# Two semaphores in turn for each of three rows of small indirect transfers

## Chip, cores and metric

One core of a Trainium2 chip. The metric is device time of one execution in microseconds (us), median over runs.

## What is computed

Four graph layers over the same 1250 nodes of 1024 features and the same 21250 edges (10000 both ways and 1250 self loops), each with a residual and a layer norm:

```python
x = layernorm(x + gcn(x, edges, W, b))                 # degree-normalised neighbour sum of x @ W + b
x = layernorm(x + sage2(x, src, dst, ...))             # two layers: h @ W_self + mean_neighbours(h) @ W_neigh + b
x = layernorm(x + gatv2(x, edges, ...))                # 4 heads of 64: softmax over the edges of a node of att . leaky(xl[src] + xr[dst])
x = layernorm(x + gated_rgcn(x, edges, edge_type, ...))# 8 relations: mean of x[src] per (node, relation), @ weight[r], then a gate
```

In the last layer the mean of each relation is the sum over the edges of that type that end in the node, divided by `maximum(count, 1)`.

## The kernel before

One function, `program`, holds a programme for each engine (`tensor`, `vector`, `scalar`, `gpsimd`, `sync`), written out by hand; the order of the lines of a programme is the order of the engine's instructions. Engines meet by semaphores only. `Signal.tick` counts what will increment a semaphore, `Waits.wait_ge` waits for a count and leaves out waits that were already made. A signal made by `landed` is one that DMAs increment when they have landed.

The edges stand in tables of 128 partitions and `ET` = 167 columns, so a transfer for all edges is a row of 167 indirect transfers of 128 elements each, all issued by GpSimd (POOL in the profile). Its programme comes to six such parts in this order:

- `add_counts` (L2300): scatter-adds of counts into the dense table `T0`, each after the previous one on its own one of three tables.
- `share` (L2317): 167 gathers of 4 bytes per edge from `CT` to `cnt[:, 1, t]`, once `ct_out` and VectorE's "cells" are there. All increment `ct_in`.
- `times` (L2329): 167 gathers of 4 bytes per edge from `BD` to `cg[:, t]`, once `bd_out` is there. All increment `cg_in`.
- `put_record` (L2322): 167 scatters of 16 bytes per edge from `rec_i[:, t, :]` into `PT`, with a bounds check, once VectorE has written `rec_i` (L1328) and `PT` is filled (`pt_fill`). All increment `pt_put`.
- gathers of rows of `XL` and `XR` into `gl` and `gr` (L2358), between which `put_logits` scatters 16 bytes per edge into `EM` (L2348), each after the one before it; they begin when `xl_out` is there.
- gathers of `YD` into `yg` (L2402).

In the three rows `share`, `times` and `put_record` no transfer waits for another of its row: the waits stand ahead of the row, and the transfers follow each other as fast as GpSimd issues them.

Each row's result is used once the whole row has landed. `ct_in` is awaited by VectorE ahead of its copy of `cnt[:, 1, :]` into the records (L1326, in the steps of layer 1 that have (2, 2) as their numbers); `cg_in` by VectorE ahead of the maximum over `cg` (L1514); `pt_put` by ScalarE ahead of `high_slab(0)` (L2037) and by SyncE ahead of `load_piece(0)`, which loads `recs_i` from `PT` (L2626 to L2630). Beside the rows TensorE, VectorE, ScalarE and SyncE work on the dense parts of layers 0 and 1: matmuls by the helper at L416 and lines L475 to L517.

Of the kernel before, what the change touches and what calls it, by code (L numbers as in the profile page):

```python
# [64 lines left out]
NPAD = TILES * 128  # L65
# [88 lines left out]
def program(nc, x, xt, src, dst, ety, w0, b0, ws0, wn0, bb0, ws1, wn1, bb1, rmsw, wdown, wl, wr, att, wup, wupt,  # L154
            wslab, wroot, bias, wgx, wgu, bgate, out):
    ctx = ExitStack()
    with ctx:
# [32 lines left out]
        def landed(name):  # L190
            s = Signal(ctx.enter_context(nc.semaphore(name)), 16)
            signals.append(s)
            return s
# [2 lines left out]
        edges, edges_to, t0_fill0, b_in = landed("edges"), landed("edges_to"), landed("t0_fill0"), landed("b_in")  # L196
        paced = [landed(f"paced{i}") for i in range(2)]
        em_fill, t0_add = landed("em_fill"), [landed(f"t0_add{i}") for i in range(3)]
        ct_out, ct_in, pt_fill, pt_put, gi_out = landed("ct_out"), landed("ct_in"), landed("pt_fill"), landed("pt_put"), landed("gi_out")
        recs_in, oh_out = landed("recs_in"), [landed(f"oh_out{i}") for i in range(2)]  # L200
        oh_in, rows_y = [landed(f"oh_in{i}") for i in range(NOH)], [landed(f"rows_y{i}") for i in range(NGB)]
        slab_in, bd_out = [landed(f"slab_in{i}") for i in range(6)], landed("bd_out")
# [1 line left out]
        w_in, t_out = [landed(f"w_in{i}") for i in range(2)], [landed(f"t_out{i}") for i in range(5)]  # L204
# [8 lines left out]
        y_out, x3_out = [landed(f"y_out{i}") for i in range(NYB)], [landed(f"x3_out{i}") for i in range(2)]  # L213
        rows_in, em_put = [landed(f"rows_in{i}") for i in range(NG)], landed("em_put")
        dg_in = landed("dg_in")
        em_in, cg_in = [landed(f"em_in{i}") for i in range(3)], landed("cg_in")
        wu_in, x2_in, bg_in = landed("wu_in"), landed("x2_in"), landed("bg_in")
        sx_in = landed("sx_in")
        late_in, zx_out = [landed(f"late_in{i}") for i in range(NLW)], [landed(f"zx_out{i}") for i in range(NZX)]
# [11 lines left out]
        adr = at("adr", [EP, 2, ET], I32, 10.375)  # L231

        cg = at("cg", [EP, ET], F32, 9)
# [640 lines left out]
        def vector(dve):  # L874
            w = Waits(dve)
# [285 lines left out]
            for i in range(NT):  # L1161
                r, a = ROWS[i], i % NX
# [76 lines left out]
            def edge_places(q, i):  # L1239
# [35 lines left out]
                elif (q, i) == (0, 6):  # L1275
                    dve.memset(blank[:, :, :], 0.0).then_inc(*V.tick())
                    w.wait_ge(*V.now())
                    dve.memset(blank_i[:, :, 0:1], FAR).then_inc(*V.tick())
                    dve.memset(blank[:, :, 1:2], 500.0).then_inc(*V.tick("blank"))
                elif (q, i) == (1, 0):  # L1280
                    w.wait_ge(*P("place"))
                    dve.tensor_copy(btot[:, :], psum.at("place")[:, 16:16 + NT]).then_inc(*V.tick())
                    dve.tensor_copy(offs[:, :], psum.at("place")[:, 0:NT]).then_inc(*psum.taken_out(V, "place"))
                    w.wait_ge(*V.now())
                    dve.tensor_scalar(out=grp[:, :], in0=btot[:, :], scalar1=255.5, scalar2=None, op0=ALU.add).then_inc(*V.tick())
                    whole(grp[:, :], 512.0)
                    dve.tensor_tensor_scan(gend[:, :], grp[:, :], grp[:, :], 0.0, ALU.add, ALU.max).then_inc(*V.tick())
                    w.wait_ge(*V.now())
                    dve.tensor_tensor(gbeg[:, :], gend[:, :], grp[:, :], ALU.subtract).then_inc(*V.tick())
                    w.wait_ge(*V.now())  # L1290
                    dve.scalar_tensor_tensor(out=offs[:, :], in0=gbeg[:, :], scalar=512.0, in1=offs[:, :], op0=ALU.mult,
                                             op1=ALU.add).then_inc(*V.tick())
                    w.wait_ge(*V.now())
                    dve.tensor_tensor(offs[:, 1:NT], offs[:, 1:NT], rank[:, 0:NT - 1, ET - 1], ALU.subtract).then_inc(*V.tick())
                    w.wait_ge(*V.now())
                    dve.tensor_scalar(out=offs[:, :], in0=offs[:, :], scalar1=-1.0, scalar2=None, op0=ALU.add).then_inc(*V.tick())
                elif (q, i) == (1, 1):
                    w.wait_ge(*V.now())
                    dve.tensor_tensor(rank[:, :, :], rank[:, :, :], offs[:, :, None].broadcast_to([EP, NT, ET]), ALU.add).then_inc(
                        *V.tick())  # L1300
                elif (q, i) == (1, 2):
                    w.wait_ge(*V.now())
                    dve.tensor_tensor(rank[:, :, :], rank[:, :, :], member[:, :, :], ALU.mult).then_inc(*V.tick())
                elif (q, i) == (1, 3):
                    w.wait_ge(*V.now())
                    dve.tensor_reduce(out=e_pos[:, :], in_=rank[:, :, :].rearrange("p i t -> p t i"), axis=AX.X, op=ALU.add).then_inc(
                        *V.tick())
                elif (q, i) == (1, 4):
                    w.wait_ge(*V.now())
                    dve.tensor_scalar(out=e_tmp[:, :], in0=e_pos[:, :], scalar1=-63.5, scalar2=None, op0=ALU.add).then_inc(*V.tick())  # L1310
                    whole(e_tmp[:, :], 128.0)
                    dve.tensor_scalar(out=e_tmp[:, :], in0=e_tmp[:, :], scalar1=float(1 - 128 * TILES), scalar2=None,
                                      op0=ALU.mult).then_inc(*V.tick())
                    w.wait_ge(*V.now())
                    dve.scalar_tensor_tensor(out=place[:, :], in0=e_pos[:, :], scalar=float(TILES), in1=e_tmp[:, :], op0=ALU.mult,
                                             op1=ALU.add).then_inc(*V.tick())
                elif (q, i) == (1, 5):
                    dve.tensor_tensor(past[:, :, :], step[0:1, 0:GROUPS, None].broadcast_to([1, GROUPS, NT]),
                                      gend[0:1, None, :].broadcast_to([1, GROUPS, NT]), ALU.is_ge).then_inc(*V.tick())
                    w.wait_ge(*V.now())  # L1320
                    dve.tensor_reduce(out=tile_f[:, :], in_=past[:, :, :], axis=AX.X, op=ALU.add).then_inc(*V.tick())
                    w.wait_ge(*V.now())
                    dve.tensor_scalar(out=tile_i[:, :], in0=tile_f[:, :], scalar1=float(NT - 1), scalar2=float(D), op0=ALU.min,
                                      op1=ALU.mult).then_inc(*V.tick("turns"))
                elif (q, i) == (2, 2):
                    w.wait_ge(*ct_in("ct"))  # L1326
                    w.wait_ge(*V.now())
                    dve.tensor_copy(rec[:, :, 2], cnt[:, 1, :]).then_inc(*V.tick("rec"))  # L1328

# [33 lines left out]
            for layer in range(2):  # L1363
# [5 lines left out]
                for q in range(4):  # L1369
                    for i in range(NT):  # L1370
# [7 lines left out]
                        t = psum.taken_out(V, "hn", layer, q, i)  # L1378
# [99 lines left out]
            for i in range(NT):  # L1478
# [4 lines left out]
                t = psum.taken_out(V, "xlr", i)  # L1483
# [8 lines left out]
            for i0, i1 in ((0, 5), (5, 9), (9, 10)):  # L1492
# [16 lines left out]
                t = V.tick("ed")  # L1509
                for i in range(i0, i1):  # L1510
                    V.at["ed", i] = V.n
                dve.tensor_tensor(ed[0:r, i0:i1, :], ed[0:r, i0:i1, :], dg[0:r, i0:i1, None].broadcast_to([r, m, 4]),
                                  ALU.add).then_inc(*t)
            w.wait_ge(*cg_in("cg"))  # L1514
            dve.tensor_scalar(out=cg[:, :], in0=cg[:, :], scalar1=1.0, scalar2=None, op0=ALU.max).then_inc(*V.tick("cg"))

            for s in (*t_out, *t_in):
# [14 lines left out]
            for b, t0 in enumerate(range(0, ET, NB)):  # L1532
                a, m = b % NG, min(NB, ET - t0)
# [74 lines left out]
            for g, (i, h) in enumerate(heads):  # L1608
                r = ROWS[i]
                if h < 3:  # L1610
                    n = (3 * g + 1) % NPT
# [5 lines left out]
                n = (3 * g + 2) % NPT  # L1617
# [186 lines left out]
        def scalar(act):  # L1804
# [229 lines left out]

            def high_slab(q):
                if q == 0:
                    w.wait_ge(*pt_put("last"))  # L2037
                elif q == 8:
                    w.wait_ge(*P("xlr", 9))
                elif q >= NS:  # L2040
                    w.wait_ge(*P("slab", q - NS))
                w.wait_ge(*slab_w[q % 6](q))
                w.wait_ge(*V("sbw"))
                act.mul(sl[q % NS][:, 0, :], sw[q % 6][:, :], sbw[:, 0, q // 16:q // 16 + 1]).then_inc(*A.tick("slab", q))
# [229 lines left out]
        def gpsimd(pool):  # L2274
# [39 lines left out]
                s.at["last",] = s.n  # L2314

            def share(t):
                pool.indirect_dma_start(  # L2317
                    out=cnt[:, 1, t:t + 1], out_offset=None, in_=CT.rearrange("a b -> (a b)").rearrange("(c d) -> c d", d=1),
                    in_offset=bass.IndirectOffsetOnAxis(ap=adr[:, 1, t:t + 1], axis=0)).then_inc(*ct_in.tick("ct"))

            def put_record(t):
                pool.indirect_dma_start(  # L2322
                    out=PT, out_offset=bass.IndirectOffsetOnAxis(ap=place[:, t:t + 1], axis=0), in_=rec_i[:, t, :],
                    in_offset=None, bounds_check=NPAD - 1, oob_is_err=True).then_inc(*pt_put.tick("last"))

            def times(t):

                w.wait_ge(*bd_out("bd"))
                pool.indirect_dma_start(  # L2329
                    out=cg[:, t:t + 1], out_offset=None, in_=BD.rearrange("a b -> (a b)").rearrange("(c d) -> c d", d=1),  # L2330
                    in_offset=bass.IndirectOffsetOnAxis(ap=adr[:, 0, t:t + 1], axis=0)).then_inc(*cg_in.tick("cg"))

            w.wait_ge(*ct_out("ct"))
            w.wait_ge(*V("cells"))
# [5 lines left out]
            w.wait_ge(*pt_fill("pt"))  # L2340
            for t in range(ET):
                put_record(t)

            def put_logits(t):
                w.wait_ge(*V("ee", t // NB))
# [69 lines left out]
        def sync(sp):  # L2415
# [207 lines left out]
            w.wait_ge(*P("xd", 2, 1))  # L2623
            for s in x2_out:
                w.wait_ge(*s("last"))
            for s in (*t_out, pt_put):  # L2626
                w.wait_ge(*s("last"))
            load_piece(0)
            w.wait_ge(*gi_out("gi"))
# [192 lines left out]
```

## Time and profile before

| | |
|---|---|
| median of 3 runs | 3943.74 us |
| the runs | 3943.74, 3977.79, 3930.79 us |
| profiled execution | 3962.53 us |
| its span | 3960.8 us |
| granted TensorE clock, mean | 0.881 |
| busy: PE, PEld, DVE, ACT, POOL | 78%, 50%, 46%, 27%, 46% of the span |
| DMA | 601.67 MB, mean 152 GB/s |

PE is TensorE's matmuls, PEld its weight loads, DVE VectorE, ACT ScalarE, POOL GpSimd, SP SyncE; POOLq is GpSimd's sequencer. The span is that of one profiled execution. A POOL transfer's duration is the time in which GpSimd makes it, not that until it has landed. "issue" is time in which an engine waited for nothing that the profile shows.

### The profile page before, as it was taken

The page shows a single profiled execution, that of the slowest core. Times are in us where ns is not written, and L with a number is a line of the kernel's source. Part 1 is how long each engine was busy: PE and PEld are TensorE (multiplying, and loading weights), DVE is VectorE, ACT ScalarE, POOL GpSimd, SP SyncE. Part 2 cuts the span into 40 slices and gives each one's busy share as a digit, 9 for nine tenths or more (in the row PEclk, how much of TensorE's full clock was granted, in tenths as well). Part 3 has the DMA queues.
Part 4 walks back from the last instruction along what each step waited for, and adds up shares of the span by engine and source line. Part 5 has one row for each costly group of instructions (what it writes and reads, how often), then busy time and mean ns, then how long its engine had stood idle before and what let it go on. Part 6 is the DMA issues. An engine that isn't in the chain of part 4 may idle for free.

```text
span 3960.8 us, 43345 instructions
## 1 busy us (share of the span) xinstructions
PE 3084.3 (78%) x16713; PEld 1984.6 (50%) x16713; DVE 1837.2 (46%) x3296; ACT 1067.1 (27%) x1341; POOL 1811.4 (46%) x1677
## 2 busy tenths in 40 slices
PE   5899324631699119999999979899989889999978
PEld 4556103520487007899644434334468575533446
DVE  7767104510453002533543433333157553598887
ACT  0123003100311001211322212212166353466654
POOL 3888771077001770000167766666002661266653
PEclk8999657865799559999999999999999899999989
DMA  8456103710243002533455544444245795988852
GB/s 280 92 107 149 30 9 103 288 54 27 78 161 107 2 3 74 172 118 109 138 168 159 171 133 148 132 120 141 76 186 194 293 379 220 328 284 272 303 179 92
DMA packets 278226, 601.67 MB, mean 152 GB/s; under 512 B 87819, under 2 KB 111392, under 8 KB 276641
## 3 DMA queue, kind: packets, MB, share of 16 engines
q1 hardware_dynamic: 97002, 277.17, 20.0%
q0 software_dynamic: 93280, 139.07, 13.0%
q10 hardware_dynamic: 87736, 182.65, 12.8%
q8 instruction: 131, 2.15, 0.2%
q14 instruction: 77, 0.62, 0.1%
HBM read 431.69 MB, written 186.42 MB: 156 GB/s over the span
## 4 chain that ended last, share of the span: by engine, by line
PE 52%; DVE 13%; another core or an unknown queue 11%; issue 10%; DMA 7%; POOL 4%; ACT 3%; SPq 1%; ACTq 0%; DVEq 0%; POOLq 0%
PE ps L416 27%; PE ps L686 5%; PE ps L687 5%; PE ps L688 5%; DVE yp L1729 2%; PE ps L421 2%; DMA yg<-YD,recs_i 1%; POOL EM L2348 1%; DMA vv<-VD 1%; PE ps L771 1%; PE ps L772 1%; PE ps L773 1%; PE ps L812 1%; DVE eqj L907 1%
## 5 line engine op out<-in xcount | busy, mean ns | idle before, releaser
L686 PE MATMUL ps<-sl,x 128*128 128x512 f16 (+1 forms) x1280 | 496.2, 388 | 39.8 <-ACT ue L2081 21.9
L687 PE MATMUL ps<-sl,x 128*128 128x512 f16 (+1 forms) x1280 | 495.5, 387 | 14.3 <-issue 13.9
L688 PE MATMUL ps<-sl,x 128*128 128x512 f16 (+1 forms) x1280 | 495.3, 387 | 11.2 <-issue 11.0
L416 PE MATMUL ps<-wb,xh 128*128 128x256 f16 (+1 forms) x2560 | 436.0, 275 | 86.5 <-issue 78.1
L2358 POOL DMA_INDIRECT gl<-XL,ei x167 | 176.3, 1056 | 534.7 <-DMA XR<-xrn 484.1
L2402 POOL DMA_INDIRECT yg<-YD,recs_i x204 | 263.2, 1290 | 267.5 <-PE ps L773 148.7
L416 PE MATMUL ps<-wb,xl 128*128 128x256 f16 (+1 forms) x1280 | 352.3, 275 | 39.2 <-issue 39.2
L2300 POOL DMA_INDIRECT T<-cnt,adr x167 | 281.1, 1683 | 94.8 <-issue 36.5
L416 PEld LDWEIGHTS ps<-wb,xh 128*128 128x128 f16 (+1 forms) x2560 | 255.6, 101 | 125.6 <-issue 87.6
L2322 POOL DMA_INDIRECT PT<-rec_i,place x167 | 163.9, 981 | 315.8 <-DVE rec_i L1328 262.6
L2348 POOL DMA_INDIRECT EM<-ee,adr x167 | 186.7, 1118 | 176.0 <-DVE sl L1473 66.1
L1729 DVE SCALAR_TENSOR_TENSOR yp<-yg,recs_i,yp 128x1024 f16<-128x1024 f32 x204 | 251.1, 1279 | 32.6 <-ACT yp L2208 30.4
L2329 POOL DMA_INDIRECT cg<-BD,adr x167 | 158.1, 946 | 229.2 <-DMA BD<-bp 174.8
L2208 ACT ACTIVATE yp<-yg,recs_i 128x1024 f16<-128x1024 f32 x204 | 228.3, 1144 | 114.8 <-DMA yg<-YD,recs_i 101.9
L812 PE MATMUL ps<-yp,hot 128*128 128x512 f16 x816 | 204.4, 395 | 44.6 <-DVE yp L1729 36.6
L686 PEld LDWEIGHTS ps<-sl,x 128*128 128x128 f16 (+1 forms) x1280 | 130.4, 102 | 208.5 <-issue 34.9
L416 PE MATMUL ps<-vv,gsh 128*128 128x512 f32 (+1 forms) x640 | 208.5, 408 | 30.2 <-DVE uu L1689 24.5
L475 PE MATMUL ps<-sf,ups 128*128 128x512 f32 x256 | 109.5, 428 | 148.4 <-issue 87.3
L930 DVE TENSOR_TENSOR sf<-rf,sf 128x512 fp32r<-128x512 f32 x128 | 88.6, 692 | 277.8 <-issue 169.4
L688 PEld LDWEIGHTS ps<-sl,x 128*128 128x128 f16 (+1 forms) x1280 | 130.6, 102 | 172.5 <-issue 33.4
L2081 ACT ACTIVATE ue<-ps,sbw 128x512 f32<-128x512 f32 (+1 forms) x160 | 109.7, 686 | 388.2 <-PE ps L688 198.2
L687 PEld LDWEIGHTS ps<-sl,x 128*128 128x128 f16 (+1 forms) x1280 | 130.5, 102 | 166.6 <-issue 29.0
(376 smaller groups left out, 6273.7 us busy)
## 6 DMA issues: line engine op xcount, KB each, us to landing
UD<-ue ACTq DMA_DIRECT2D x144, 256.0 KB
uu<-UD SPq DMA_DIRECT2D x72, 512.0 KB, 6.9
YD<-yo ACTq DMA_DIRECT2D x72, 512.0 KB
rf<-in_L_gnn_weight ACTq DMA_DIRECT2D x128, 256.0 KB
sw<-in_L_gnn_weight SPq DMA_DIRECT2D x128, 256.0 KB
EM<-neg ACTq DMA_DIRECT2D x40, 625.0 KB
eb<-EM SPq DMA_DIRECT2D x9, 2500.0 KB, 9.5
slab<-T SPq DMA_DIRECT2D x27, 625.0 KB, 6.2
```

Source lines behind the costliest of these rows:

```text
L416: i = pe.matmul(ap, l, r, start=(q == 0), stop=(q == len(pairs) - 1))
L686: pe.matmul(ps[0:r, :], high, t[:, 0, :], start=(k == 0), stop=False)
L687: pe.matmul(ps[0:r, :], high, t[:, 1, :], start=False, stop=False)
L688: i = pe.matmul(ps[0:r, :], low, t[:, 0, :], start=False, stop=(k == 7))
L812: ins = pe.matmul(psum.at("sums", g, j)[:, :], hot[g % NOH][:, m, :], yp[t % NGB][:, h, 512 * j:512 * j + 512], start=(m == 0 and h == 0), ...
L1729: dve.scalar_tensor_tensor(out=yp[a][:, 1, :], in0=yg[a][:, :], scalar=recs[:, t, 2:3], in1=yp[a][:, 0, :], op0=ALU.mult, op1=ALU.subtract ...
L2208: act.mul(yp[a][:, 0, :], yg[a][:, :], recs[:, t, 2:3]).then_inc(*A.tick("yh", t))
L2300: return pool.indirect_dma_start(out=flat, out_offset=bass.IndirectOffsetOnAxis(ap=adr[:, n, t:t + 1], axis=0), in_=cnt[:, n, t:t + 1], in ...
L2322: pool.indirect_dma_start(out=PT, out_offset=bass.IndirectOffsetOnAxis(ap=place[:, t:t + 1], axis=0), in_=rec_i[:, t, :], in_offset=None, ...
L2348: pool.indirect_dma_start(out=diag, out_offset=bass.IndirectOffsetOnAxis(ap=adr[:, 0, t:t + 1], axis=0), in_=ee[:, t, :], in_offset=None, ...
L2358: pool.indirect_dma_start(out=to[a][:, m, :], out_offset=None, in_=table, in_offset=bass.IndirectOffsetOnAxis(ap=ei[:, row, t:t + 1], axis ...
L2402: pool.indirect_dma_start(out=yg[a][:, :], out_offset=None, in_=YD, in_offset=bass.IndirectOffsetOnAxis(ap=recs_i[:, t, 0:1], axis=0), bou ...
```

## The change

Each of the three rows gets two semaphores in place of one. Transfer t increments semaphore t % 2 of its row, and from t = 2 on it first waits until transfer t − 2 has landed. Who waited for the whole row now waits for the last count of both semaphores. In `times` the wait stands behind that on `bd_out`.

```diff
-        ct_out, ct_in, pt_fill, pt_put, gi_out = landed("ct_out"), landed("ct_in"), landed("pt_fill"), landed("pt_put"), landed("gi_out")
+        ct_out, pt_fill, gi_out = landed("ct_out"), landed("pt_fill"), landed("gi_out")
+        ct_in, pt_put, cg_in = ([landed(f"{n}{i}") for i in range(2)] for n in ("ct_in", "pt_put", "cg_in"))
...
                 elif (q, i) == (2, 2):
-                    w.wait_ge(*ct_in("ct"))
+                    for a in ct_in:
+                        w.wait_ge(*a("last"))
...
-            w.wait_ge(*cg_in("cg"))
+            for a in cg_in:
+                w.wait_ge(*a("last"))
...
                 if q == 0:
-                    w.wait_ge(*pt_put("last"))
+                    for a in pt_put:
+                        w.wait_ge(*a("last"))
...
             def share(t):
+                if t >= 2:
+                    w.wait_ge(*ct_in[t % 2](t - 2))
                 pool.indirect_dma_start(
                     out=cnt[:, 1, t:t + 1], out_offset=None, in_=CT.rearrange("a b -> (a b)").rearrange("(c d) -> c d", d=1),
-                    in_offset=bass.IndirectOffsetOnAxis(ap=adr[:, 1, t:t + 1], axis=0)).then_inc(*ct_in.tick("ct"))
+                    in_offset=bass.IndirectOffsetOnAxis(ap=adr[:, 1, t:t + 1], axis=0)).then_inc(*ct_in[t % 2].tick(t))
 
             def put_record(t):
+                if t >= 2:
+                    w.wait_ge(*pt_put[t % 2](t - 2))
                 pool.indirect_dma_start(
                     out=PT, out_offset=bass.IndirectOffsetOnAxis(ap=place[:, t:t + 1], axis=0), in_=rec_i[:, t, :],
-                    in_offset=None, bounds_check=NPAD - 1, oob_is_err=True).then_inc(*pt_put.tick("last"))
+                    in_offset=None, bounds_check=NPAD - 1, oob_is_err=True).then_inc(*pt_put[t % 2].tick(t))
 
             def times(t):
 
                 w.wait_ge(*bd_out("bd"))
+                if t >= 2:
+                    w.wait_ge(*cg_in[t % 2](t - 2))
                 pool.indirect_dma_start(
                     out=cg[:, t:t + 1], out_offset=None, in_=BD.rearrange("a b -> (a b)").rearrange("(c d) -> c d", d=1),
-                    in_offset=bass.IndirectOffsetOnAxis(ap=adr[:, 0, t:t + 1], axis=0)).then_inc(*cg_in.tick("cg"))
+                    in_offset=bass.IndirectOffsetOnAxis(ap=adr[:, 0, t:t + 1], axis=0)).then_inc(*cg_in[t % 2].tick(t))
...
-            for s in (*t_out, pt_put):
+            for s in (*t_out, *pt_put):
                 w.wait_ge(*s("last"))
             load_piece(0)
```

## Rows read from the trace of the kernel before

**Rows 1.** The page's forty slices, TensorE and GpSimd, and its chain by engine.
```profile
PE   5899324631699119999999979899989889999978
...
POOL 3888771077001770000167766666002661266653
...
PE 52%; DVE 13%; another core or an unknown queue 11%; issue 10%; DMA 7%; POOL 4%; ACT 3%; SPq 1%; ACTq 0%; DVEq 0%; POOLq 0%
```

**Rows 2.** Busy time of each engine (instructions) by stretch; its first line names the columns.
```profile
core 0: us, PE busy (x) PEld busy (x) DVE busy (x) ACT busy (x) POOL busy (x), PEclk, DMA share, GB/s
38.00:399.00 361.00, 318.01 (x1338) 216.09 (x1339) 273.55 (x882) 74.20 (x119) 280.71 (x167) 0.91 0.62 145
399.00:640.00 241.00, 54.35 (x174) 31.32 (x173) 19.60 (x30) 11.61 (x19) 160.29 (x168) 0.56 0.09 21
640.00:787.00 147.00, 106.09 (x453) 77.64 (x451) 91.72 (x166) 35.57 (x57) 0.00 (x0) 0.91 0.70 251
787.00:1030.00 243.00, 69.19 (x186) 41.13 (x187) 30.77 (x60) 11.20 (x18) 158.06 (x167) 0.55 0.14 42
...
1262.00:1500.00 238.00, 49.71 (x209) 21.18 (x207) 6.46 (x11) 3.98 (x7) 163.87 (x167) 0.53 0.05 12
...
1500.00:1560.00 60.00, 60.00 (x544) 54.15 (x543) 14.75 (x36) 8.84 (x19) 0.00 (x0) 0.99 0.26 93
1964.00:2770.00 806.00, 740.60 (x3239) 327.86 (x3238) 329.27 (x443) 173.82 (x254) 536.86 (x496) 0.95 0.47 146
```

**Rows 3.** The chain of waits from 1250 to 1510 us, by line.
```profile
by line: issue 72.4%; PE ps L416 27.6%
```

**Rows 4.** Timeline at 1458 us: start, duration, instruction, idle before it and its releaser.
```profile
1458.55 0.10 PEld L416 LDWEIGHTS ps<-wb,xh 128*128 128x128 f16 x1 [2.69 <-issue]
1459.95 0.37 PE L416 MATMUL ps<-wb,xh 128*128 128x256 f16 x1 [2.43 <-issue]
```

**Rows 5.** The three rows by tile or line: ns min/median/max, first and last start.
```profile
L2317 POOL DMA_INDIRECT cnt<-CT,adr x167: 944/945/1466, 399.7 to 612.1; - x167
...
L2329 POOL DMA_INDIRECT cg<-BD,adr x167: 943/945/962, 787.8 to 999.4; - x167
...
L2322 POOLq MOVE  x167: 29/29/709, 1262.1 to 1467.6; - x167
L2322 POOL DMA_INDIRECT PT<-rec_i,place x167: 974/980/1225, 1262.9 to 1479.1; - x167
```

**Rows 6.** Timelines of TensorE: a matmul at speed again behind each of the three rows.
```profile
634.42 0.79 PE L475 MATMUL ps<-sf,ups 128*128 128x512 f32 x1 [44.29 <-ACT vf L1826]
...
1021.79 0.63 PE L517 MATMUL ps<-ylo,bp 128*98 128x512 f32 x1
...
1497.21 0.42 PE L416 MATMUL ps<-hlo,am 128*128 128x256 f16 x1
```

**Rows 7.** Timelines of GpSimd and TensorE in the logits stage, 2496 to 2541 us.
```profile
2496.42 0.95 POOL L2358 DMA_INDIRECT gr<-XR,ei  x1 [0.30 <-issue]
...
2536.26 0.95 POOL L2358 DMA_INDIRECT gr<-XR,ei  x1 [0.30 <-issue]
...
2540.21 0.59 PE L687 MATMUL ps<-sl,x 128*128 128x512 f16 x1 [0.79 <-issue]
```

**Rows 8.** Waits of GpSimd: us in total, times, longest.
```profile
POOL gl L2358 <- DMA XR<-xrn: 484.1, 1, 484.1
POOL PT L2322 <- DVE rec_i L1328: 262.6, 1, 262.6
```

**Rows 9.** Timeline of GpSimd at 2771 us, the last transfers into EM.
```profile
2771.45 1.00 POOL L2348 DMA_INDIRECT EM<-ee,adr  x1 [3.74 <-DVE sl L1473]
2774.79 1.08 POOL L2348 DMA_INDIRECT EM<-ee,adr  x1 [2.34 <-DMA EM<-ee,adr]
...
2781.02 0.98 POOL L2348 DMA_INDIRECT EM<-ee,adr  x1 [1.97 <-DVE sl L1473]
2783.91 1.07 POOL L2348 DMA_INDIRECT EM<-ee,adr  x1 [1.91 <-DMA EM<-ee,adr]
```

**Rows 10.** The first load from PT, by its line.
```profile
L2630 SPq DMA_DIRECT2D recs_i<-PT x1: 424/424/424, 1942.0 to 1942.0; - x1
```

More of the change, by code:

```diff
@@ L215, in program @@
         dg_in = landed("dg_in")
-        em_in, cg_in = [landed(f"em_in{i}") for i in range(3)], landed("cg_in")
+        em_in = [landed(f"em_in{i}") for i in range(3)]
         wu_in, x2_in, bg_in = landed("wu_in"), landed("x2_in"), landed("bg_in")
@@ L2342, in gpsimd @@
                 put_record(t)
+            for a in (*ct_in, *cg_in, *pt_put):
+                a.at["last",] = a.n
             def put_logits(t):
```

## Prediction

> **What bounds the kernel now.** I read the page's forty slices first. TensorE is busy nearly everywhere, except in three troughs where its digit falls to 0, 1 or 2, and the chain that ended last spends 11% on "another core or an unknown queue" and 10% on "issue" [rows 1], which is 0.21 × 3960.8 = 832 us in which no visible work is done. Next comes the table of stretches [rows 2]. In 399 to 640, 787 to 1030 and 1262 to 1500, 722 us in all, TensorE is busy for 54, 69 and 50 us, at a granted clock of 0.53 to 0.56 (about 1.2 of 2.4 GHz), VectorE and ScalarE for less, and DMA shares are 0.05 to 0.14. Exactly these three stretches hold the three rows of 167 small transfers that GpSimd issues without a pause, and the stretches before and after them run at a busy TensorE and a clock above 0.9.
>
> In the third stretch the chain of waits puts 72% on "issue" [rows 3]: TensorE waits for nothing that the profile shows. The timeline there gives a weight load and a matmul each once per 2.80 us, so one instruction per 1.40 us, with 2.43 to 2.69 us of idleness put down to issue [rows 4]. So it isn't late data: the engines step, but slowly, while the row runs. I call this starving. The three rows are issued at (612.1−399.7)/166 = 1.28, (999.4−787.8)/166 = 1.27 and (1479.1−1262.9)/166 = 1.30 us per transfer [rows 5]. TensorE comes back at speed only at 634.4, 1021.8 and 1497.2 [rows 6], that is 21, 21 and 17 us after the last transfer of each row has ended (0.95 us after its start), as if a backlog were worked off: 21/167 = 0.13 and 17/167 = 0.10 us per transfer. So I estimate that one transfer costs the core 1.40 us of something, against 1.27 to 1.30 us of pace; a row whose pace is above about 1.40 should leave no backlog and no starving.
>
> Two stretches test that estimate. The counts, 167 scatter-adds in 361 us or 2.15 us each, run beside a TensorE that is busy for 318 of 361 us; the logits stage has 496 small transfers in 806 us, 1.63 us each, and TensorE is busy for 741 [rows 2]. But inside it a burst of 32 transfers from 2496.42 to 2536.26 (39.84/31 = 1.285 us each) ends with TensorE waiting on issue up to 2540.2, 3 us after the burst [rows 7]; 3/32 + 1.285 = 1.38. GpSimd itself is no bound: it waits 262.6 us for rec_i and 484.1 us for XR between the rows [rows 8].
>
> **The change, part by part.** Added: for each of 501 transfers a wait for the transfer two before it, 165 in each row that can bind. No instruction of work and no byte is added or taken away; only the pace can change, and with it the starving. So the price is decided by the pace under the cap.
>
> Pace of put_record. The nearest row is EM's tail, also a 16-byte indirect scatter with bounds check, with one under way: of its five starts in a row, four of which stand, the first two are 3.34 us apart and the last two 2.89, the longest and the shortest gap [rows 9]. Two under way halve that: 1.45 to 1.67 us, against 1.30 now. Either end lies above 1.40. The wait rides on the register move ahead of the transfer, which today runs up to 1479.1−1467.6 = 11.5 us ahead of it [rows 5]; that lead goes.
>
> Pace of share and times. No such gather with a cap is in the trace. Upper bound: the same 1.45 to 1.67. Lower bound: no register move stands among their rows [rows 5], and in put_record the move comes 1262.9−1262.1 = 0.8 us ahead of its transfer, so without it (2.89−0.8)/2 to (3.34−0.8)/2 = 1.05 to 1.27 us, which is no slower than today's pace; the cap would then never bind. I take the lower bound, since the lines of these gathers are transfers alone: 1.27 to 1.30, unchanged, still starved.
>
> The Trainium skill ("DMA: Bandwidth & Descriptors", section "Anatomy of one DMA — SWDGE (gpsimd) path") gives a fixed cost of about 2.0 us for one transfer from GpSimd, most of it completion; by it two under way could start one each 1.0 us (an estimate from that page) and the cap would bind in none of the rows, which is the rival of no change below. EM's gaps of 2.89 to 3.34 us bear it out only in part, being longer.
>
> What a relieved row gives back. The work of 1262 to 1500 is 209 matmuls; in 1500 to 1560 the same kind runs at 60.0/544 = 0.110 us each, so 23 us, and 238−23 = 215 us are saved. In 787 to 1030 there are 186, at the 147/453 = 0.325 us of the stretch before: 60 us, 183 saved. In 399 to 640 there are 174, at 361/1338 = 0.27: 47 us, 194 saved [rows 2]. All three: 592.
>
> What becomes late next. A relieved put_record row lasts at most 167 × 1.67 = 279 us, to 1541; its first user is the load of recs_i at 1942.0 [rows 10], which moves to 1942−215 = 1727: 186 us are left. GpSimd then waits for XR, 484.1 us today; with 215 us less in front of it and 62 us more of row it still waits 207. If all three rows were relieved, the gathers behind them could start at 1964−592 = 1372, and 501 transfers from 399 fit before that up to (1372−399)/501 = 1.94 us each; a longer pace would make GpSimd the bound. Without the relief the longer row still has the 484 us as cover, as far as starving doesn't last with it.
>
> **Sum.** The profiled execution took 3962.5 us (span 3960.8), 18.8 above the median of 3943.7. 3962.5 − 215 = 3747.5, and at the median's level 3747.5 − 18.8 = 3728.7: **3729 us**. Its own range is 3715 to 3870: below, the lowest run lies 13 under the median; above, half of the row still starved (+108) and the highest run's 34.
>
> **The rivals.**
>
> *No change (A).* The cap binds in no row, or binds in put_record without ending the starving: 3944. For it: if a transfer lands within 2 × 1.3 us of its start, no third is under way even now, and EM's shortest gap less the move is 2.09. Against it: the move's 11.5 us of lead shows that put_record isn't held by landings today.
>
> *Times too (C).* In times' stretch the DMA queues have work once the core isn't starved: the stretch before it runs at a share of 0.70 and 251 GB/s [rows 2]. Landings come later then, two under way need more than 2.80 us, and the row relieves itself: 3962.5 − 215 − 183 − 18.8 = 3546. Against it: the stretch starts starved within a few transfers and stays so, at a share of 0.14, where landings are quick.
>
> *All three (D).* What starves the core is the number under way, not the pace: 3962.5 − 592 − 18.8 = 3352. Against it: DMA shares of 0.05 to 0.14, and a burst in the logits stage that starves at three kinds of transfer side by side. The Trainium skill ("DMA: Bandwidth & Descriptors", "Queues, rings and completion order") has each DMA engine take its queues in turn, a packet at a time; by that rule a deep queue of small transfers holds up all others, instruction loads among them, and the cap would give this time. The low shares don't bear it out.
>
> *Slower (E).* Starving hangs on the unbroken row at any pace below the logits stage's 1.63, not on 1.40; then it lasts as long as the row, and each 0.1 us of pace costs 16.7 us per row. With all three at 1.50 (+0.20 to 0.23, so 3 × 167 × 0.22 = 110): 4054. It decides over 2% (79 us) from a pace of 1.28 + 79/501 = 1.44 on in all three rows. For it: put_record's lower bound is 1.45, and no row of the trace lies between 1.30 and 1.63. Against it: the backlogs give 1.38 to 1.40 four times over.
>
> **How the numbers follow.** put_record alone relieved (B) 0.34, A 0.30, C 0.17, D 0.09, E 0.10. The gather rows' pace is bounded from both sides and the starving's threshold is inferred, so no case has half. B, C and D are faster by over 2% (what a measurement here can tell from no change): 0.60; A within 2%: 0.30; E slower: 0.10. The range leaves out D and E, 0.19: low 3500, C with a quarter of share's 194 as well; high 3990, A with put_record still starved and stretched to 1.58 us (+47).
>
> **What would show it.** Right: the register moves of put_record lie two transfers ahead and not nine; its pace is 1.45 to 1.67; the stretch of the third trough has a busy TensorE at a clock above 0.9; share and times keep 1.27 to 1.30 and their troughs. Wrong: put_record's pace below 1.40 with the trough in place (A), troughs gone in the gather rows at an unchanged pace (D, it's the number under way), or at a longer one (C); a trough that lasts through a longer row (E).

## Result, and the profile after

The changed kernel takes 3457.3 us against 3958.2 us in ten runs of each; the ratio is 0.8685 with a 95% interval of [0.8633, 0.8737]. The forecast was 3729 us, a ratio of 3729/3944 = 0.946, with a range down to 3500. The time falls between the rivals C (3546) and D (3352). Ratios here leave out executions that lie over about 1.5% above a kernel's fastest (so 0.8685 and not 3457.3/3958.2 = 0.873, and without one of 6674.9 us of the kernel with two memsets after every second scatter); the profiled execution below (span 3562.6 us) is one of these, so what is left of the troughs is probably larger in it than in most.

The page of the changed kernel, TensorE and GpSimd in forty slices and the chain by engine, beside [rows 1]:

```profile
PE   5899977798229999999899899899798999899888
...
POOL 3888754555765430026757566730136720767743
...
PE 65%; DVE 13%; DMA 8%; issue 8%; ACT 3%; SPq 1%; another core or an unknown queue 0%; ACTq 0%; DVEq 0%; POOL 0%; POOLq 0%
```

One trough is left of three, and "another core or an unknown queue" fell from 11% to nothing. GpSimd's rows, read by line in the trace of the changed kernel as in [rows 5]:

```profile
L2323 POOL DMA_INDIRECT cnt<-CT,adr x167: 942/946/4202, 401.6 to 744.4; - x167
...
L2339 POOL DMA_INDIRECT cg<-BD,adr x167: 942/945/1912, 745.6 to 996.2; - x167
...
L2330 POOLq MOVE  x167: 29/29/29, 996.1 to 1301.0; - x167
L2330 POOL DMA_INDIRECT PT<-rec_i,place x167: 972/978/2991, 997.5 to 1302.5; - x167
```

The paces are 342.8/166 = 2.07, 250.6/166 = 1.51 and 305.0/166 = 1.84 us per transfer, against 1.28, 1.27 and 1.30. These are means over the rows. The moves of put_record no longer run ahead: 1301.0 and 1302.5 are one transfer apart. GpSimd's waits name what holds the rows:

```profile
POOL gl L2370 <- DMA XR<-xrn: 255.3, 1, 255.3
...
POOL cnt L2323 <- DMA cnt<-CT,adr: 141.8, 99, 5.6
...
POOL PT L2330 <- DMA PT<-rec_i,place: 66.0, 30, 5.1
...
POOL cg L2339 <- DMA cg<-BD,adr: 49.1, 59, 4.2
```

share waits 99 times for its own transfer two before, up to 5.6 us. The stretches, with the columns of [rows 2]:

```profile
401.00:745.00 344.00, 275.95 (x1578) 217.00 (x1577) 213.77 (x387) 94.44 (x166) 176.72 (x168) 0.91 0.57 192
745.00:880.00 135.00, 122.70 (x1055) 104.79 (x1053) 50.08 (x89) 19.13 (x38) 78.37 (x81) 0.96 0.33 109
880.00:1060.00 180.00, 45.67 (x142) 15.12 (x142) 6.41 (x10) 3.85 (x6) 122.43 (x129) 0.50 0.07 17
1100.00:1300.00 200.00, 191.52 (x1727) 173.42 (x1725) 73.14 (x135) 39.59 (x72) 100.24 (x99) 0.97 0.41 134
```

share now runs beside a TensorE that is busy for 276 of 344 us, and the first half of times beside one that is busy for 123 of 135 us, at 135/81 = 1.67 us per transfer. Then, from about 880, the core starves again at a granted clock of 0.50, with the cap in force. In that trough the rows of times and of put_record look like this:

```profile
919.58 0.94 POOL L2339 DMA_INDIRECT cg<-BD,adr  x1 [0.36 <-issue]
920.87 0.94 POOL L2339 DMA_INDIRECT cg<-BD,adr  x1 [0.35 <-issue]
922.20 0.94 POOL L2339 DMA_INDIRECT cg<-BD,adr  x1 [0.39 <-DMA cg<-BD,adr]
...
1067.46 0.98 POOL L2330 DMA_INDIRECT PT<-rec_i,place  x1 [0.30 <-issue]
1069.07 0.98 POOL L2330 DMA_INDIRECT PT<-rec_i,place  x1 [0.63 <-issue]
1070.36 0.98 POOL L2330 DMA_INDIRECT PT<-rec_i,place  x1 [0.30 <-issue]
```

times goes at about 1.3 us, with two under way at most, and the core starves all the same. put_record inherits the trough and goes at (1070.36−1067.46)/2 = 1.45; TensorE comes back while it runs, between 1060 and 1100.

### The profile page after: what moved, and what is told of

Same layout as the page of the kernel before. It is cut to its first block, busy times and chain, and to the rows that moved or that the text cites. A ratio compares the mean times of both kernels' runs of the same rounds, so it can differ in the third digit from the quotient of the medians.

```text
span 3562.6 us, 43347 instructions
## 1 busy us (share of the span) xinstructions
PE 3075.5 (86%) x16713; PEld 1977.4 (56%) x16713; DVE 1841.2 (52%) x3296; ACT 1066.7 (30%) x1341; POOL 1840.9 (52%) x1677
## 3 DMA queue, kind: packets, MB, share of 16 engines
q0 software_dynamic: 93280, 139.07, 14.6%
## 4 chain that ended last, share of the span: by engine, by line
PE 65%; DVE 13%; DMA 8%; issue 8%; ACT 3%; SPq 1%; another core or an unknown queue 0%; ACTq 0%; DVEq 0%; POOL 0%; POOLq 0%
PE ps L417 30%; PE ps L687 8%; PE ps L689 8%; PE ps L688 8%; DVE yp L1732 3%; DMA yg<-YD,recs_i 3%; PE ps L422 2%; DMA YD<-yo 1%; PE ps L476 1%; DMA vv<-VD 1%; PE ps L478 1%; DVE eqj L908 1%; PE ps L477 1%; DVE eqj L905 1%; DMA slab<-T 1%
## 5 line engine op out<-in xcount | busy, mean ns | idle before, releaser
L688 PE MATMUL ps<-sl,x 128*128 128x512 f16 (+1 forms) x1280 | 497.0, 388 | 13.5 <-issue 12.5
L417 PE MATMUL ps<-wb,xh 128*128 128x256 f16 (+1 forms) x2560 | 444.6, 278 | 70.6 <-issue 59.2
L2414 POOL DMA_INDIRECT yg<-YD,recs_i x204 | 272.6, 1336 | 259.5 <-DMA YD<-yo 146.5
L2323 POOL DMA_INDIRECT cnt<-CT,adr x167 | 176.7, 1058 | 167.3 <-DMA cnt<-CT,adr 141.8
L1475 DVE SCALAR_TENSOR_TENSOR sl<-sw,sbw,sl 128x512 f16<-128x512 f32 x128 | 94.6, 763 | 258.5 <-ACT sl L2048 177.7
L688 PEld LDWEIGHTS ps<-sl,x 128*128 128x128 f16 (+1 forms) x1280 | 130.6, 102 | 169.6 <-issue 32.6
L417 PE MATMUL ps<-hhi,am 128*128 128x256 f16 (+3 forms) x800 | 189.4, 281 | 38.7 <-issue 38.6
```

What stands on the lines that cost most here:

```text
L417: i = pe.matmul(ap, l, r, start=(q == 0), stop=(q == len(pairs) - 1))
L688: pe.matmul(ps[0:r, :], high, t[:, 1, :], start=False, stop=False)
L2323: pool.indirect_dma_start(out=cnt[:, 1, t:t + 1], out_offset=None, in_=CT.rearrange("a b -> (a b)").rearrange("(c d) -> c d", d=1), in_off ...
L2414: pool.indirect_dma_start(out=yg[a][:, :], out_offset=None, in_=YD, in_offset=bass.IndirectOffsetOnAxis(ap=recs_i[:, t, 0:1], axis=0), bou ...
```

## Experiments

The theory is a backlog: each of these transfers costs the core about 1.40 us of something, a row issued faster starves every engine, and waits help only by making the pace (the time from one transfer's start to the next) longer. Its rival is that the number under way starves the core.

**One row at a time.** Each kernel is the changed one with the cap left in a single row.

```diff
             def share(t):          # and times; or two others of the three
-                if t >= 2:
-                    w.wait_ge(*ct_in[t % 2](t - 2))
```

> Only put_record keeps its wait for the transfer two before; share and times run uncapped. Pace theory (a transfer costs the core about 1.40 us, a row issued faster than that leaves a backlog and starves every engine): put_record's pace becomes 1.44 us or more and its trough goes, the other two troughs stay at 1.27 to 1.28 us per transfer: about 215 us less than before, ratio 0.945. Theory of the number under way: the same, 0.945. If the gain of the whole change comes from one long relief that starts in share, this kernel stays near 1.00.

> Only share keeps its wait. Pace theory: in a core that isn't starved yet, other transfers make share's landings late, its pace is above 1.5 us and its trough goes (about 190 us); times and put_record run uncapped at 1.27 to 1.30 us and starve as before: ratio 0.95. If share can't get out of a trough that it enters, as the prediction had it: 1.00.

> Only times keeps its wait. Pace theory: share and put_record starve as before; times starts in a busy stretch and is relieved as long as the DMA queues have other work, so between 0 and 183 us are saved: ratio 0.955 to 1.00, and the part of the row that runs at under 1.40 us per transfer shows the trough. Prediction's step: 1.00, pace 1.27.

Measured: put_record alone 0.9467 [0.9407, 0.9526], share alone 0.9586 [0.9530, 0.9643], times alone 0.9593 [0.9529, 0.9657]. In the order above, the capped row of each by line, and its stretch:

```profile
L2328 POOL DMA_INDIRECT PT<-rec_i,place x167: 972/977/2729, 1248.5 to 1589.9; - x167
...
1248.00:1590.00 342.00, 333.16 (x3020) 300.54 (x3018) 123.58 (x240) 54.30 (x95) 169.59 (x167) 0.99 0.39 126
```

```profile
L2323 POOL DMA_INDIRECT cnt<-CT,adr x167: 942/946/3633, 403.6 to 746.6; - x167
...
403.00:747.00 344.00, 272.40 (x1516) 213.71 (x1515) 213.97 (x387) 94.54 (x166) 175.47 (x168) 0.90 0.57 192
747.00:959.00 212.00, 37.92 (x156) 15.82 (x154) 7.52 (x10) 3.79 (x6) 159.09 (x168) 0.53 0.08 20
```

```profile
L2335 POOL DMA_INDIRECT cg<-BD,adr x167: 942/945/2016, 772.2 to 1079.6; - x167
...
772.00:1080.00 308.00, 264.40 (x2037) 223.84 (x2038) 153.51 (x283) 66.93 (x129) 165.13 (x167) 0.93 0.40 130
```

Each cap frees its own row and no other: in the second kernel the uncapped times, from 747 on, starves as before. The paces are 2.06, 2.07 and 1.85 us. The gains of 5.3, 4.1 and 4.1% add to 13.5%, and the whole change gives 13.2%. The trough in times was freed almost whole here and only in part in the changed kernel, where the row stands beside other work.

**A slower pace without a wait for any transfer.** The caps of some rows go, and GpSimd makes small memsets of its own scratch after each transfer.

```diff
             for t in range(ET):
                 share(t)
+                for _ in range(4):          # 2, 3 or 4; the same in times
+                    w.wait_ge(*G.now())
+                    pool.memset(pause[:, :], 0.0).then_inc(*G.tick())
```

> No cap in any row; instead GpSimd makes two small memsets of its own scratch after each transfer of the three rows, which slow the pace without a wait for any transfer. Pace theory: if the pace comes out above 1.40 us, all three troughs are gone whatever the number under way: about 592 us less than before, 3370, ratio 0.85. Theory of the number under way: without a cap the troughs stay, ratio 1.00 or above.

> share and times run uncapped, with four small memsets of scratch after each transfer; two of them made the pace 1.375 us and left weak troughs, so four should give about 1.65. put_record keeps its cap. Pace theory: no trough is left anywhere, ratio 0.85 to 0.87, not slower than the changed kernel (0.8685), though no gather waits for another. Theory of the number under way: the gathers' troughs stay, ratio about 0.945 as with put_record's cap alone.

With two memsets in all rows: 0.8958 [0.8897, 0.9019]. With four in share and times, and put_record's cap: 0.8421 [0.8372, 0.8470], faster than the changed kernel though no gather waits for another. The stretches of the three rows, first with two memsets, then with four:

```profile
401.00:649.00 248.00, 151.04 (x571) 102.30 (x570) 105.28 (x176) 43.53 (x71) 209.62 (x500) 0.79 0.41 134
675.00:913.00 238.00, 104.57 (x331) 61.75 (x332) 58.93 (x123) 31.40 (x62) 196.72 (x499) 0.59 0.20 60
1108.00:1435.00 327.00, 318.49 (x2895) 288.15 (x2894) 118.46 (x228) 54.38 (x95) 208.45 (x499) 0.99 0.38 125
```

```profile
399.00:707.00 308.00, 243.99 (x1286) 188.18 (x1286) 188.20 (x347) 90.50 (x157) 250.06 (x831) 0.90 0.57 193
708.00:1002.00 294.00, 286.96 (x2600) 259.42 (x2599) 119.71 (x213) 54.41 (x104) 238.69 (x834) 0.98 0.41 134
1004.00:1336.00 332.00, 325.62 (x2841) 284.85 (x2840) 129.96 (x280) 58.47 (x93) 171.60 (x167) 1.00 0.36 117
```

Two memsets make a pace of 1.375 us in the gathers wherever GpSimd runs steadily, just under 1.40: the troughs are weaker, not gone. GpSimd itself is held up at times in these two rows, so that their means, (648.3−401.4)/166 = 1.49 and (912.3−675.4)/166 = 1.43, lie above 1.40. In put_record two make 1.88 us in steady stretches, (1434.1−1108.5)/166 = 1.96 on average, and it is free. Four make 294/167 = 1.76 us in times, and TensorE is busy for 287 of 294.

**The changed kernel with three memsets in share and times.** The edit is the one above, with the caps left in.

> The changed kernel with three small memsets after each transfer of share and times, for a pace of at least about 1.5 us also where landings are quick. Pace theory: the trough that the changed kernel still has from about 880 to 1080 us goes, some 100 us: ratio 0.84 to 0.85. If that trough has another cause than times' quick pace: 0.87.

Measured: 0.8617 [0.8566, 0.8669]. The trough from 880 to 1080 is gone, so times' quick pace was its cause, but part of the gain was lost elsewhere. First the stretch, then a new row among TensorE's waits, and ScalarE at the moment at which that wait ends:

```profile
880.00:1080.00 200.00, 191.46 (x1729) 173.33 (x1728) 73.41 (x136) 39.41 (x71) 133.80 (x405) 0.98 0.39 130
...
PE ps L418 <- DVE xrn L1488: 61.9, 1, 61.9
...
1393.48 2.56 ACT L2049 ACTIVATE sl<-sw,sbw 128x512 f16<-128x512 f32 x4 [71.71 <-DMA PT<-rec_i,place]
```

put_record's last transfer now starts at 1391.3, and the stage behind it waits for its landing, ScalarE for 71.7 us and TensorE, through VectorE, for 61.9: the length of the rows has become the bound, at (768.3−400.5)/166 = 2.2 and (1089.2−769.8)/166 = 1.9 us per gather.

**Three under way, and four.**

```diff
-                if t >= 2:
-                    w.wait_ge(*ct_in[t % 2](t - 2))
+                if t >= 3:                                   # three under way, on a ring of three semaphores
+                    w.wait_ge(*ring[t % 3]("share", t - 3))
...
+                if t % 4 == 0 and t:                         # other kernel: four, then all four landed
+                    w.wait_ge(*ct_in[0](t - 2))
+                    w.wait_ge(*ct_in[1](t - 1))
```

> Three under way in place of two, on three semaphores that the rows share; between rows all three are drained. Pace theory: put_record's cap no longer binds (2.89/3 = 0.96 us against 1.30) and its trough is back; share's landings of about 2 x 2.07 = 4.1 us give 4.1/3 = 1.38, right at the limit, so it is relieved in part or not: ratio 0.93 to 1.00. Theory of the number under way with a limit above three: 0.87.

> No cap of two; each of the rows waits after every four transfers until all four have landed, so up to four are under way, without a pause between them. Mean pace (3 x 1.25 + about 2.5)/4 = 1.56 us in a quiet core, longer in a busy one. Theory of the mean pace, with a backlog that the pause works off: no trough, ratio 0.84 to 0.87. Theory of the number under way: four is more than the three that gave 0.99, so 0.99.

Three: 0.9912 [0.9877, 0.9947]. Four with a drain: 0.8659 [0.8560, 0.8758], as good as the change's two. Three by stretch:

```profile
400.00:612.00 212.00, 57.24 (x182) 33.37 (x178) 23.39 (x34) 11.61 (x19) 159.86 (x168) 0.59 0.10 24
776.00:1001.00 225.00, 70.83 (x327) 53.63 (x327) 53.01 (x118) 26.90 (x56) 157.50 (x167) 0.64 0.19 58
1217.00:1437.00 220.00, 54.50 (x291) 30.92 (x288) 8.20 (x14) 4.68 (x8) 163.62 (x167) 0.56 0.07 17
```

Four with a drain, by stretch, and TensorE's longest wait:

```profile
401.00:777.00 376.00, 312.95 (x1913) 250.91 (x1912) 224.71 (x408) 101.11 (x180) 177.03 (x167) 0.92 0.56 190
778.00:1103.00 325.00, 314.68 (x2859) 284.37 (x2858) 125.87 (x232) 57.31 (x106) 165.35 (x168) 0.99 0.38 126
...
PE ps L417 <- DVE xrn L1487: 82.3, 1, 82.3
```

More under way at a longer mean pace (376/167 = 2.25 us) is free, fewer at a shorter one (212/167 = 1.27) starves. That is against the number under way. With four, too, the rows' length is what is late next, 82 us of it.

**Half of each transfer.**

```diff
-                    out=PT, out_offset=bass.IndirectOffsetOnAxis(ap=place[:, t:t + 1], axis=0), in_=rec_i[:, t, :],
+                    out=PT, out_offset=bass.IndirectOffsetOnAxis(ap=place[0:64, t:t + 1], axis=0), in_=rec_i[0:64, t, :],
```

> No cap in any row; each transfer of put_record carries the records of 64 partitions and not of 128 (half of the records are left out). If what a transfer costs the core goes with its elements, the cost falls to about 0.7 us, below the row's pace, and the third trough goes: ratio 0.945. If it is a cost of each transfer: 1.00, trough as before.

The kernel leaves out the records of the other 64 partitions, so its results are wrong and only its time and trace count. Measured: 0.9985 [0.9958, 1.0013]; the trough stays, with TensorE busy for 38 of 207 us. So in this row the cost is one of each transfer and not of its elements. GpSimd's timeline near the end of the row, TensorE's return behind it, and the stretch between them show the cost itself:

```profile
1431.97 0.91 POOL L2326 DMA_INDIRECT PT<-rec_i,place  x1 [0.30 <-issue]
1433.18 0.91 POOL L2326 DMA_INDIRECT PT<-rec_i,place  x1 [0.30 <-issue]
1434.40 1.00 POOL L2326 DMA_INDIRECT PT<-rec_i,place  x1 [0.31 <-issue]
...
1451.10 1.10 POOL L2326 DMA_INDIRECT PT<-rec_i,place  x1 [0.30 <-issue]
1452.50 1.10 POOL L2326 DMA_INDIRECT PT<-rec_i,place  x1 [0.30 <-issue]
...
1480.40 0.63 PE L417 MATMUL ps<-wb,xh 128*128 128x256 f16 x2
...
1453.60:1480.00 26.40, 4.84 (x13) 1.35 (x13) 0.00 (x0) 0.00 (x0) 0.00 (x0) 0.50 0.00 0
```

Up to 1434 the row goes mostly at 1.21 us; from there on each transfer takes 1.10 in place of 0.91 and the pace is 1.40. Up to there 153 transfers were issued in 1434.4−1246.2 = 188.2 us, and at 1.40 us 134 of them would be done: 19 are left. After the last one has ended, at 1453.6, TensorE needs 26.8 us to be back, 19 times 1.40. The backlog theory counts out.

The stretch between them also says where the backlog is not. From 1453.6 to 1480 GpSimd does nothing and the DMA engines move nothing (share 0.00), and still TensorE makes only 13 matmuls, as against 164 in the 20 us behind. So what is worked off there is neither GpSimd's work nor bytes that wait for a DMA engine.

**Shorter rows.** No caps; three memsets in the gathers; in put_record one after each transfer, one after every second, or two after every second.

```diff
             for t in range(ET):
                 put_record(t)
+                for _ in range(1):          # or range(t % 2), or range(2 * (t % 2))
+                    w.wait_ge(*G.now())
+                    pool.memset(pause[:, :], 0.0).then_inc(*G.tick())
```

> No caps; three small memsets after each transfer of share and times (pace about 1.515 us by the step from 1.375 with two), one after each of put_record (about 1.75). Pace theory: no trough; the rows are some 40 to 90 us shorter than with four memsets and put_record's cap, and there the end of put_record came 20 us ahead of the gathers behind it, so the kernel gains part of that: ratio 0.82 to 0.84. If a trough comes back, the limit lies above 1.5 us and the ratio is above 0.85.

> As the kernel with three memsets and one, but in put_record one after every second transfer only (mean pace 1.30 + half of 0.45, about 1.53 us). Theory of the mean pace: still no trough, put_record's row some 40 us shorter; ratio 0.81 to 0.84. If unevenly spaced transfers starve the core, put_record's trough is back: 0.87 or more.

> No caps; three small memsets after each transfer of share and times; in put_record two after every second transfer. One memset there hid in the gap between transfers (pace 1.28 us), two gave 1.88, so the mean should be (1.28 + 1.88)/2 = 1.58 us, above the 1.39 that starved and the 1.44 that got free. Pace theory: no trough in any row, and put_record ends some 100 us earlier than with four memsets and its cap (about 1236 for 1336 us), which lets the next stage start earlier: ratio 0.815 to 0.842. If put_record's limit lies above 1.58 us, its trough is back and the ratio is 0.87 or more.

The first two missed: 0.8933 [0.8840, 0.9026] and 0.8976 [0.8892, 0.9060]. One memset doesn't slow put_record at all, as it fits into the gap between two transfers:

```profile
1039.78 0.98 POOL L2327 DMA_INDIRECT PT<-rec_i,place  x1 [0.18 <-issue]
1040.75 0.13 POOL L2356 MEMSET pause<- 128x8 f32 x1
1041.06 0.98 POOL L2327 DMA_INDIRECT PT<-rec_i,place  x1 [0.18 <-issue]
...
683.00:951.00 268.00, 266.64 (x2437) 240.41 (x2435) 113.60 (x206) 44.22 (x86) 222.12 (x665) 1.00 0.37 123
952.00:1188.00 236.00, 62.76 (x290) 33.27 (x289) 13.64 (x21) 10.49 (x17) 182.14 (x333) 0.55 0.11 30
```

(the first kernel: timeline of put_record, then the stretches of times and of put_record). So these two ran put_record at 1.28 us in steady stretches, with means over the row, stalls included, of (1187.7−952.3)/166 = 1.42 and (1187.5−956.1)/166 = 1.39, and its trough is back; on unevenly spaced transfers the second says nothing. The first is a counter-test all the same: an instruction between two transfers that doesn't lengthen the pace doesn't relieve the core. times, at (950.2−682.9)/166 = 1.61 us, leaves TensorE busy throughout.

With two after every second transfer: 0.8464 [0.8428, 0.8499]. put_record goes at (1225.0−953.0)/166 = 1.64 us without a wait for any transfer, and its trough is gone:

```profile
953.00:1226.00 273.00, 264.74 (x2398) 239.54 (x2396) 109.16 (x206) 44.38 (x74) 187.11 (x333) 0.98 0.41 134
...
POOL gl L2374 <- DMA XR<-xrn: 126.3, 1, 126.3
```

So put_record's limit lies below 1.64 too. The further gain that was expected isn't there: GpSimd ends 111 us earlier than with four memsets and then waits 126.3 us for XR, so the end of its rows no longer holds up the next stage.

**The logits stage.** As the last kernel, with two memsets after each gather of `gl` and `gr`.

> As the kernel before it in this call, and two small memsets after each gather of the logits stage, whose bursts ran at 1.285 us per transfer and ended in waits on issue. Pace theory: TensorE's idle time on issue at the three lines of that stage (65 us in the kernel before) shrinks, and the kernel gains 0 to 40 us on the one without them. If GpSimd is the bound there, the 334 x 0.125 = 42 us of memsets show: up to 42 us slower.

Measured: 0.8427 [0.8396, 0.8458] beside 0.8464; the intervals overlap, so a gain isn't certain. TensorE's first line of that stage (L688, the three relations' matmuls), without and with these memsets, in one fence each; the last columns are idle time and what ended it:

```profile
L688 PE MATMUL ps<-sl,x 128*128 128x512 f16 (+1 forms) x1280 | 498.1, 389 | 50.2 <-ACT ue L2086 21.3 <-issue 14.6 <-ACT sl L2049 13.8
```

```profile
L688 PE MATMUL ps<-sl,x 128*128 128x512 f16 (+1 forms) x1280 | 499.5, 390 | 86.7 <-ACT ue L2086 75.8 <-ACT sl L2049 6.6 <-issue 4.3
```

The waits on issue of the three lines fell from 14.6 + 12.0 + 16.5 = 43 to 4 us, which fits the same cause (the 65 us of the expectation are all idle time of these lines before the change, of which ScalarE ended 21.9); the time went into waits for ScalarE, from 21 to 76 us.

## Why the prediction missed

**What bounds the kernel: held.** Starving at a pace below about 1.40 us per transfer was inferred from the backlogs behind the rows; the half transfers show 1.40 directly. (Of those backlogs the 21 us behind share is the weakest: TensorE's first matmul there waited for ScalarE [rows 6].) By mean pace, rows without memsets starved at 1.27 to 1.36 (the last is times with three under way), and rows at 1.61, 1.64, 1.76 and 1.96 left TensorE free. How sharp the limit is stays open. The gathers with two memsets had weaker troughs at a steady 1.375, and put_record starved at means of 1.39 and 1.42 and got free at 1.45, but GpSimd's own stalls in a starving row lengthen its mean, and a backlog that stands also takes time to go.

**put_record: held in size, not in its pace.** The cap alone gave a ratio of 0.9467 where 3729/3944 = 0.946 was forecast. The pace of 1.45 to 1.67 us was measured only where the core starves (1.45); in a free core its mean is 2.06, above the upper end, which cost nothing because the row had cover. So the size came out although the pace behind it didn't.

**The step that failed: "I take the lower bound, since the lines of these gathers are transfers alone: 1.27 to 1.30, unchanged, still starved."** The lower bound had the cap never binding. share went at 2.07 and times at 1.85 us when capped alone, above the upper bound of 1.67 as well, and 165 and 162 us were saved (0.0414 and 0.0407 of 3984). Both bounds came from EM's tail, where the DMA share is 0.30 (2765 to 2787 us); in share's relieved row it is 0.57. share enters its row in a busy core, where GpSimd waits up to 5.6 us for a landing, and then two under way hold the row above 1.40; the core stays busy, and so, by this reading, landings stay late. The argument against rival C, that the stretch starts starved and stays so, was the wrong way round: the row itself starves the core, and a row that starts slowly enough never does. Rival C had this mechanism for times; it holds for share first.

**Why not all 592 us.** The same loop runs the other way. Where landings get quick, as from about 880 us, the gathers go at 1.3 us with two under way, and the core starves until put_record, at 1.45, lets it out. In the profiled execution TensorE is busy for 46 of those 180 us. That the pace is the cause is shown by the kernel with cap and three memsets; that landings get quick because other transfers thin out is argued only from the order of things (the DMA share falls from 0.40 at 850 to 860 us to 0.03 at 870 to 880, where the granted clock is still 1.00). Where no trough is left, with four memsets, the saving is 3965.1−3348.0 = 617 us, so 592 was about the right price for the three.

**Rivals C and D** lie 89 us above and 105 us below the measured time. D has the wrong cause. The Trainium skill ("DMA: Bandwidth & Descriptors", "Queues, rings and completion order") has each DMA engine take its queues in turn, a packet at a time; by that rule another queue waits for one packet of this row at its turn and not for the depth of it, the opposite of what the prediction drew from it. The trace speaks against the queue's depth as well: the core starves for 26.4 us at a DMA share of 0.00, and four under way, drained before the next four, leave it free.

**Rival A's price for a gather** doesn't hold in a busy core. The Trainium skill's fixed cost of about 2.0 us for one such transfer ("DMA: Bandwidth & Descriptors", "Anatomy of one DMA — SWDGE (gpsimd) path") would let two under way go at 1.0 us (an estimate). In share's busy stretch the cap binds at 2.07; in the trough of the changed kernel it hardly binds, at about 1.3, but uncapped rows go at 1.27 to 1.30 too, so 1.0 itself couldn't show.

**Rival E** had a row below 1.63 us per transfer starve for its whole length. times at 1.61 us, in the first kernel under "Shorter rows", has TensorE busy for 267 of 268 us.

**What is late next: held.** The rows had cover in the changed kernel (GpSimd still waits 255 us for XR); it is used up at about 2 us per transfer, mean over all three rows (1391.3−400.5)/500 = 1.98 and (1421.0−401.4)/500 = 2.04, as the kernels in which TensorE waits 62 and 82 us behind put_record show, near the 1.94 that was worked out.

## What to carry to other kernels

Where all engines idle on "issue" beside an unbroken row of small transfers, measure the pace of the row against the pace that the core can take, and lengthen the pace just past it; a cap on the number under way does this only while landings are late. Price a wait for a landing from rows of the stretch in which it will run, with the stretch relieved, not from one with about half its DMA share. Then look at who needs the end of the row: two kernels here gave part of the gain back because the rows grew too long. Four memsets after each gather, with put_record's cap, gave 0.8421 where the change gave 0.8685.

## What was not expected of the hardware

The runs read as if a small indirect transfer cost 1.40 us of something that all engines share; for put_record's scatters it is the same with 128 elements and with 64. In the kernel with half transfers GpSimd ran 19 transfers ahead and was then held to 1.40 us itself. In the two troughs of uncapped put_record rows looked at, TensorE steps at 2.80 us per matmul, or 1.40 us per instruction, at a pace of 1.30 ([rows 4]) as at 1.21. In the three troughs of [rows 2] the granted clock is 0.53 to 0.56 (about 1.2 of 2.4 GHz), and the DMA shares are 0.05 to 0.14. Starving outlasts the row by 17 to 27 us, with nothing left for GpSimd or the DMA engines to do in the case shown above. Which resource it is was not found. A memset of 0.11 to 0.13 us after a scatter hides in the gap of 0.30 us between two transfers, and a second one lengthens the steady pace from 1.28 to 1.88.
